# Moving the closing matmul results of three pieces from two PSUM banks into the four banks of the score tiles

## The chip, the cores and the metric

The kernel runs on the eight cores of one Trainium2 chip. Each core takes one row of the batch (1024 tokens of 128 channels); the cores do not exchange anything. The metric is the device time in microseconds of the slowest core. A core has five engines that run at the same time, each through its own list of instructions in order: TensorE (PE, with its weight loads as PEld), VectorE (DVE), ScalarE (ACT), GpSimd (POOL) and SyncE (SP), which here issues the DMAs. They meet through semaphores. TensorE writes its results into PSUM, which has eight banks of 512 float32 values in each partition; DVE and ACT read them from there.

## The reference

One transformer layer: attention with three kinds of heads, then a feed-forward net with ternary weights.

```python
x = x + layernorm(attn(layernorm(x)))   # 16 heads of 8 channels, rotary q and k, causal softmax:
                                        # 6 ordinary heads, 4 hyperbolic ones (1/(eps + arccosh distance)),
                                        # 6 with normalised q and k; then y @ proj_w.T + proj_b
x = x + layernorm(ffn(layernorm(x)))    # relu(x @ Wq1.T + b1) @ Wq2.T + b2, Wq = clip(round(W/(mean|W|+eps)))
```

All of it is float32, on an input of 8 x 1024 x 128.

## The kernel before, in words

The 1024 tokens of a core are eight blocks of 128. All work is cut into stages, and one list written out by hand (`ORDER`, read into `STAGES`) gives their order. Each engine walks through this one list and issues, in that order, its own share of every stage; what an engine finds for itself in a later stage it cannot pull ahead of an earlier one.

The attention computes scores of keys against queries (`fill`, TensorE into PSUM tile `psS`, two buffers of two banks each, so four banks), their exponentials (ScalarE, `Pt`), and weighted sums of values (`pv`, `h_pv`, into `psO`, two banks). Everything else that TensorE produces goes through the two banks of `psM`: these are the units of `IN_BANKS`. Unit number n of the list `UNITS` uses bank n modulo 2, and TensorE may start it only when unit n - 2 has been read out (`bank_free`, on the semaphores `misc_free`).

The end of the work is the closing of four pieces of tokens, `PIECES`: piece 0 is the first four blocks, piece 1 the next two, pieces 2 and 3 one block each. A piece p is closed by these stages:

- `yT` (L703): its attention output is transposed by TensorE; ACT (DVE for piece 0) copies it to `cT` in SBUF (L1005);
- `proj` (L818): the projection; DVE adds the bias (L1341), takes the layer norm's statistics (L1080, L1084), and ACT or POOL makes the reciprocal deviation (`vare_c`, `rstd_c`, L886 and L888 on ACT);
- `c_mid` (L1089, L1354): DVE normalises, adds the residual, takes the statistics of the second norm; ACT makes the deviation;
- `c_norm` (L1089) and `cT` (L703): DVE normalises, TensorE transposes, ACT copies out (L1005);
- `f1` (L831): first layer of the net, 512 columns of output a unit (piece 1 has two such units, pieces 2 and 3 one each); ACT reads a unit out with bias and relu into `qk` (L1013);
- `f2` (L840): second layer; DVE adds the bias (L1341) and takes statistics; `c_out` normalises, adds the residual (L1369), and SyncE stores the rows.

The list ends so, after the last score tile (`fill`):

```
... h_inv ot_h ot pv*2 oev yT hv proj h_pv oev_h h_exp ot h_exp ot_h oev h_pv
hv oev_h yT c_mid ot_h ot yT c_norm cT c_out proj*2 f1 c_mid*2 f1 cT*2 f1 c_norm*2 f2 f1 f2 c_out f2 c_out*2
```

Here `c_norm*2` of pieces 2 and 3 stands behind `cT*2`; the two lie on different engines and meet through the semaphore `ln_out`. The two units `f1` of piece 1 are called f1(1,0) and f1(1,2) below, after piece and first block of outputs; the other stages go by the piece, as cT(2), f1(2), f2(3). A float32 matmul stands as two instructions in the trace.

Of the kernel before, what the change touches and what calls it, by code (L numbers as in the profile page):

```python
# [19 lines left out]
HALF = T // 2  # L20
# [51 lines left out]
def step_units(step):  # L72

    return [(0, 4)] if span(step)[1] <= 256 else [(0, 2), (2, 4)]
# [21 lines left out]
def sums_before(g, c):  # L96

    return OUTS[int(g == HYP_GROUP)].index(sums(g, c)[0])


SUNITS = [(n, u) for n in range(NPOS) for u in step_units(POSITIONS[n][1])]
# [95 lines left out]
def in_order():  # L197
    left = {name: iter(stages) for name, stages in stages_by_kind().items()}
    stages = []
    for word in ORDER.split():  # L200
        name, _, count = word.partition("*")
        stages += [next(left[name]) for _ in range(int(count or 1))]
    assert all(next(rest, None) is None for rest in left.values())
    return stages


STAGES = in_order()
# [19 lines left out]
def count_before(u, name, groups=range(HYP_GROUP + 1)):  # L227

    return sum(v[0] == name and (len(v) < 3 or v[1] in groups) for v in STAGES[:STAGES.index(u)])
# [3 lines left out]
E_KINDS = ("xT", "qkv", "split")  # L233
HS = [u for u in STAGES if u[0] == "hs"]
DEVIATIONS = [("a_stats", 0), ("a_stats", 1)] + [(what, p) for p in range(len(PIECES)) for what in ("proj", "c_mid", "f2")]
IN_BANKS = ("hs", "ht", "max", "mth", "mb", "mts", "ot", "yT", "proj", "cT", "f1", "f2", "w_tot")
UNITS = [u for u in STAGES if u[0] in IN_BANKS]
UNIT_AT = {u: i for i, u in enumerate(UNITS)}
EUNITS = [u for u in STAGES if u[0] in E_KINDS]
E_AT = {u: i for i, u in enumerate(EUNITS)}  # L240
NE = 4
# [27 lines left out]
def build(nc, x, wqkv, wproj, bproj, curv, w1, b1, w2, b2, consts, out):  # L269
    with ExitStack() as ctx:  # L270
# [3 lines left out]
        def pb(name, shape, dt=F32):  # L274
            return ctx.enter_context(nc.psum_tensor(name, shape, dt))

        def sem(name):
            return ctx.enter_context(nc.semaphore(name))
# [92 lines left out]
        cT = xT[:, 0:HALF]  # L371
# [7 lines left out]
        psS = pb("psS", [P, 2, 2 * HALF])  # L379
# [31 lines left out]

        early_full = sem("early_full")
        early_free = [sem(f"early_free{i}") for i in range(NE)]
        misc_full = sem("misc_full")
        misc_free = [sem(f"misc_free{i}") for i in range(2)]
        s_full = sem("s_full")
        s_free = [sem(f"s_free{i}") for i in range(2)]
# [93 lines left out]
        def arguments_out(e, k):  # L511

            for u in [u for u in HS if u[1] == k][-2:]:
                evacuated(e, u)
# [39 lines left out]
        def reached(e, s, n):  # L554
            if n > 0:
                e.wait_ge(s, n)
# [6 lines left out]
        def misc(u, rows=P):  # L563
            if u in E_AT:
                n = E_AT[u] % NE
                return psS[0:rows, n // 2, HALF * (n % 2):HALF * (n % 2) + HALF]
            return psM[0:rows, UNIT_AT[u] % 2, :]

        def computed(e, u):
            if u in E_AT:  # L570
                e.wait_ge(early_full, E_AT[u] + 1)
            else:
                e.wait_ge(misc_full, UNIT_AT[u] + 1)

        def evacuated(e, u):
            if u in E_AT:
                e.wait_ge(early_free[E_AT[u] % NE], E_AT[u] // NE + 1)
            else:
                e.wait_ge(misc_free[UNIT_AT[u] % 2], UNIT_AT[u] // 2 + 1)

        def bank_free(e, u):
            if u in E_AT:
                reached(e, early_free[E_AT[u] % NE], E_AT[u] // NE)
            else:
                reached(e, misc_free[UNIT_AT[u] % 2], UNIT_AT[u] // 2)

        def filled(u):
            return early_full if u in E_AT else misc_full

        def freed(u):  # L590
            return early_free[E_AT[u] % NE] if u in E_AT else misc_free[UNIT_AT[u] % 2]

        def hyp_rows(e, u):
# [16 lines left out]
        def group_ready(e, g, c):  # L610

            if g == HYP_GROUP:
                for a in range(2):
                    for h in range(0, N_HYP, 2):
                        evacuated(e, ("ht", c, a, h))
                return
            b = [g in groups for groups in BUNDLES].index(True)
            for i in range(c + 1):
                e.wait_ge(bundle_loaded[b][i], N_LOAD)
            if g < len(STD_SETS):  # L620
                e.wait_ge(ones_in, N_ONES)
# [73 lines left out]
        def _(e):  # L695
            e.wait_ge(first_in, 3 * 16)

            def transposes(u, sources, rows=P, idm=ident):
                o = misc(u, rows)
                if idm is identb:  # L700
                    o = o.bitcast(BF16)
                for n, src in enumerate(sources):
                    last = nc.tensor.transpose(o[:, P * n:P * n + P], src, idm)  # L703
                last.then_inc(filled(u), 1)

            def fill(n, hr):

                g, st = POSITIONS[n]
                t0, w, diag = span(st)
                s = STEPS[st][1]  # L710
                i = S_AT[n, hr]
                reached(e, s_free[i % 2], i // 2)
                if i < 2:
                    for v in EUNITS[-NE:]:
                        evacuated(e, v)
                o = scores_of(i, hr[1] - hr[0], w)
                per = 1 if hr[1] - hr[0] == 2 else 2
                for h in range(0, hr[1] - hr[0], per):
                    for j in range(h, h + per):
                        slot = G * g + hr[0] + j  # L720
                        last = nc.tensor.matmul(o[:, j, :], keys(slot, s), queries(slot, t0, w),  # L721
                                                start=j == h, stop=not diag, skip_group_check=True)
                    if diag:
                        last = nc.tensor.matmul(o[:, h:h + per, 0:P], identb, mask_kq.unsqueeze(1).broadcast_to([P, per, P]),  # L724
                                                start=False, stop=True, skip_group_check=True)
                last.then_inc(s_full, 1)

            def weighted_sum(tile, g, st, done):

                t0, w, _ = span(st)  # L730
                c, s = STEPS[st]
                for h in range(G):
                    o = t0 - HALF * c
                    last = nc.tensor.matmul(psO[32 * h:32 * h + 32, int(g == HYP_GROUP), o:o + w],  # L734
                                            V[:, s, VW * (G * g + h):VW * (G * g + h) + 32], tile[:, h, 0:w],
                                            start=s == 0, stop=s >= HB * c, tile_position=(0, 32 * h),
                                            skip_group_check=True)
                last.then_inc(done, 1)

            def also_evacuated(u, v):  # L740
                evacuated(e, v)

            def unit(u):
# [64 lines left out]
                elif what == "yT":  # L808

                    first, nb = PIECES[u[1]]  # L810
                    also_evacuated(u, [v for v in UNITS if v[0] == "ot" and v[2] <= first < v[2] + v[3]][-1])
                    transposes(u, [yn[:, first + n, :] for n in range(nb)])
# [32 lines left out]
                    nc.tensor.matmul(misc(u)[:, 0:2], ones[:, :], wsum[:, :], start=True, stop=True).then_inc(filled(u), 1)  # L845

            for u in STAGES:
                if u[0] in IN_BANKS or u[0] in E_KINDS:
                    unit(u)
                if u[0] == "fill":  # L850
                    _, n, hr = u
                    g, st = POSITIONS[n]
                    c = STEPS[st][0]
                    if hr[0] == 0 and (n == 0 or (g, c) != (POSITIONS[n - 1][0], STEPS[POSITIONS[n - 1][1]][0])):
                        e.wait_ge(kb_set, 1)
                        group_ready(e, g, c)
                        if g < len(STD_SETS):
                            e.wait_ge(mrow_loaded[g][c], len(STD_SETS[g]) * 16)
                    fill(n, hr)
                if u[0] == "pv":  # L860
                    n = u[1]
                    g, st = POSITIONS[n]
                    for hr in step_units(st):

                        i = S_AT[n, hr]
                        e.wait_ge(s_free[i % 2], i // 2 + 1)

                    reached(e, oev_ready[0], max(count_before(u, "oev", range(HYP_GROUP)), sums_before(g, STEPS[st][0])))
                    weighted_sum(Pt[:, n % PR, :, :], g, st, pv_done)
                if u[0] == "h_pv":  # L870
                    k = u[1]
                    e.wait_ge(hp_ready, k + 1)

                    reached(e, oev_ready[1], max(count_before(u, "oev", [HYP_GROUP]), sums_before(HYP_GROUP, STEPS[k][0])))
                    weighted_sum(Rt[:, k % RR, :, :], HYP_GROUP, k, hpv_done)
# [641 lines left out]
```

## Time and profile before

| | us |
|---|---|
| time, three runs | 248.42, 248.45, 251.32 (median 248.45) |
| the profiled execution, its own time | 248.75 |
| its span (first to last instruction), slowest core | 247.0 |
| spans of the eight cores | 243.5 to 247.0 |
| busy in the span: PE, DVE, ACT, POOL | 176.5, 190.1, 196.3, 147.5 |

The span is that of core 0 in the profiled execution, and the execution's time stands 1.75 us above it. Busy times are sums over the whole span; the change touches only its end, so that the views of the last 27 us count.

### The profile page before, as it was taken

What the parts mean: (1) busy time and instruction counts of PE and PEld (TensorE: products, weight loads), DVE (VectorE), ACT (ScalarE), POOL (GpSimd) and SP (SyncE); (2) the same over time, 40 slices, a digit from 0 to 9 for tenths busy, and PEclk for the clock granted to TensorE, in tenths of its full rate; (3) what the DMA queues carried; (4) which work ended last, traced back from release to release, by engine and by line L of the source; (5) the groups of instructions that cost most, each with busy time, mean ns of one, the idle gap of its engine ahead of it and who ended that gap; (6) DMA issues with size and microseconds to landing.
All of it is one profiled execution on the core that took longest, in us unless ns stands there. A gap on an engine that the chain in (4) does not pass through costs nothing.

```text
span 247.0 us, 3781 instructions; the slowest of 8 cores (243.5 to 247.0 us)
## 1 busy us (share of the span) xinstructions
PE 176.5 (71%) x1108; PEld 82.6 (33%) x1122; DVE 190.1 (77%) x467; ACT 196.3 (79%) x225; POOL 147.5 (60%) x125
## 2 busy tenths in 40 slices
PE   0453824768689877778687788798639778985892
PEld 0323603224333422223233224232205222742591
DVE  3278999898989587997999899888867865349715
ACT  2486857697599897999999999999946999982632
POOL 8675080898658969795042559870890879682001
PEclk9995895556999999999999956999988999999578
DMA  3820144304104300000000000000000000000101
GB/s 81 238 8 7 53 134 128 102 3 172 52 2 112 82 0 0 3 0 0 5 0 0 5 0 1 0 3 0 0 3 3 0 0 3 0 4 0 42 0 44
DMA packets 6085, 7.97 MB, mean 32 GB/s; under 512 B 810, under 2 KB 5106, under 8 KB 5778
## 3 DMA queue, kind: packets, MB, share of 16 engines
q1 hardware_dynamic: 6066, 7.73, 11.0%
q8 instruction: 10, 0.16, 0.3%
q14 instruction: 9, 0.07, 0.1%
HBM read 5.56 MB, written 2.10 MB: 31 GB/s over the span
## 4 chain that ended last, share of the span: by engine, by line
DVE 40%; PE 37%; ACT 10%; issue 8%; DMA 3%; POOL 1%; SPq 1%; DVEq 0%; ACTq 0%; another core or an unknown queue 0%
DVE mx L1229 12%; PE psO L734 12%; PE psM L783 6%; PE psS L721 5%; ACT Pt L895 4%; DVE Rt L1114 4%; PE psM L703 3%; DVE Ut L1107 3%; PE psM L840 3%; DMA kc<-consts 3%; DVE early L1107 2%; PE psS L762 2%; PE psM L752 2%; DVE xn L1089 2%; DVE msp L1278 1%
## 5 line engine op out<-in xcount | busy, mean ns | idle before, releaser
L1229 DVE TENSOR_REDUCE mx<-psM 128x1 f32<-128x512 f32 (+4 forms) x96 | 59.3, 653 | 7.6 <-PE psM L787 3.9
L895 ACT ACTIVATE Pt<-psS 128x1024 f32<-128x1024 f32 (+2 forms) x60 | 53.6, 938 | 11.0 <-PE psS L724 8.0
L783 PE MATMUL psM<-KA,QA 128*128 128x512 bf16 (+3 forms) x114 | 35.6, 358 | 19.1 <-DVE mx L1229 11.6
L494 POOL TENSOR_TENSOR Rt<-Rt,Ut 128x2048 f32<-128x2048 f32 (+1 forms) x6 | 22.9, 3809 | 30.0 <-ACT Rt L907 30.0
L721 PE MATMUL psS<-QA,KA 128*128 128x512 bf16 (+3 forms) x139 | 35.4, 341 | 3.7 <-ACT Pt L895 2.9
L538 POOL TENSOR_TENSOR Rt<-Rt,mB 128x2048 f32<-128x2048 f32 (+3 forms) x10 | 33.5, 3348 | 5.2 <-DVE mB L1269 2.7
L734 PE MATMUL psO<-Pt,V 128*32 128x512 f32 (+3 forms) x288 | 28.9, 498 | 1.1 <-issue 0.5
L783 PEld LDWEIGHTS psM<-KA,QA 128*128 128x128 bf16 x120 | 10.8, 102 | 47.6 <-DVE mx L1229 31.2
L531 POOL TENSOR_SCALAR Rt<-Rt,rcv 128x512 f32<-128x512 f32 (+3 forms) x36 | 22.4, 622 | 4.8 <-ACT Rt L911 2.0
L494 POOL TENSOR_TENSOR Rt<-Rt,early 128x1536 f32<-128x1536 f32 (+2 forms) x6 | 18.5, 3088 | 9.2 <-ACT Rt L907 9.2
L721 PEld LDWEIGHTS psS<-QA,KA 128*128 128x128 bf16 x144 | 13.0, 100 | 22.8 <-ACT Pt L895 8.8
L752 PE MATMUL psM<-QA,KA 128*128 128x512 bf16 (+3 forms) x45 | 14.0, 367 | 8.9 <-DVE Rt L1114 5.0
L911 ACT ACTIVATE Rt<-Rt 128x2048 f32<-128x2048 f32 (+3 forms) x12 | 17.6, 1484 | 2.1 <-POOL Rt L494 2.1
L903 ACT ACTIVATE Rt<-Rt,negone 128x2048 f32<-128x2048 f32 (+3 forms) x12 | 18.9, 1574 | 0.0
L937 ACT ACTIVATE Rt<-Rt 128x2048 f32<-128x2048 f32 (+3 forms) x12 | 17.7, 1491 | 1.0 <-POOL Rt L1462 0.9
L930 ACT ACTIVATE Rt<-Rt 128x2048 f32<-128x2048 f32 (+3 forms) x12 | 17.7, 1482 | 0.0
L907 ACT ACTIVATE Rt<-Rt 128x2048 f32<-128x2048 f32 (+3 forms) x12 | 17.6, 1482 | 0.1
L724 PE MATMUL psS<-kb,identb 128*128 128x128 bf16 (+1 forms) x72 | 17.0, 242 | 0.4 <-ACT Pt L895 0.2
L1107 DVE TENSOR_SCALAR Ut<-psM 128x512 f32<-128x512 f32 x20 | 13.3, 685 | 4.4 <-PE psM L752 3.5
L1404 POOL TENSOR_TENSOR vare_c<-mv_c,epsln 128x4 f32<-128x4 f32 (+1 forms) x5 | 1.0, 199 | 25.7 <-DVE mv_c L1084 25.7
L787 PE MATMUL psM<-kb,identb 128*128 128x128 bf16 (+2 forms) x56 | 15.0, 268 | 0.6 <-DVE Ut L1107 0.6
L926 ACT ACTIVATE Rt<-Rt 128x2048 f32<-128x2048 f32 (+3 forms) x9 | 12.1, 1350 | 0.0
(165 smaller groups left out, 368.7 us busy)
## 6 DMA issues: line engine op xcount, KB each, us to landing
QA<-q_parts SPq DMA_DIRECT2D x6, 192.0 KB
KA<-k_parts SPq DMA_DIRECT2D x6, 192.0 KB
q_parts<-sp SPq DMA_DIRECT2D x2, 384.0 KB, 2.6
k_parts<-sp SPq DMA_DIRECT2D x2, 384.0 KB, 2.9
QA<-q_parts SPq DMA_DIRECT2D x6, 96.0 KB
KA<-k_parts SPq DMA_DIRECT2D x6, 96.0 KB
x<-x SPq DMA_DIRECT2D x2, 256.0 KB, 4.9
w_sb<-w SPq DMA_DIRECT2D x2, 256.0 KB, 7.3
```

The source lines that it names most:

```text
L494: engine.tensor_tensor(tile(k), tile(k), Ut[k % 2][:, :, 0:span(k)[1]], ALU.add).then_inc(pass_done_by, 1)
L531: last = engine.tensor_scalar(d, d, rcv[:, h:h + 1], EPS_HYP, ALU.mult, ALU.add)
L538: engine.tensor_tensor(tile(k), tile(k), mB[:, :, t0 - HALF * c:t0 - HALF * c + w], ALU.subtract).then_inc(sub_done[place("shift", k)], 1)
L721: last = nc.tensor.matmul(o[:, j, :], keys(slot, s), queries(slot, t0, w), start=j == h, stop=not diag, skip_group_check=True)
L734: last = nc.tensor.matmul(psO[32 * h:32 * h + 32, int(g == HYP_GROUP), o:o + w], V[:, s, VW * (G * g + h):VW * (G * g + h) + 32], tile[:, ...
L752: last = nc.tensor.matmul(misc(u)[:, w * h:w * h + w], keys(slot, STEPS[k][1]), queries(slot, t0, w), start=True, stop=True, skip_group_ch ...
L783: last = nc.tensor.matmul(o[:, s - s0, :], queries(s, P * tb, P), KA[:, kh, s, 0:kn], start=s == s0, stop=not diag, skip_group_check=True)
L895: nc.scalar.activation(Pt[:, n % PR, hr[0]:hr[1], 0:w], scores_of(i, hr[1] - hr[0], w), ACT.Exp).then_inc(s_free[i % 2], 1)
L903: nc.scalar.activation(tile(k), tile(k), ACT.Ln, bias=negone[:, :]).then_inc(h_ln, 1)
L930: nc.scalar.activation(tile(k), tile(k), ACT.Exp, scale=-1.0).then_inc(score_ready, 1)
L1107: last = nc.vector.tensor_scalar(x, score, ARG_MIN, None, ALU.max)
L1229: nc.vector.tensor_reduce(mx[:, kh, i0:i0 + ns, tb], misc(u)[:, 0:ns * kn].rearrange("p (s k) -> p s k", s=ns), AX.X, ALU.max if s0 < N_ST ...
```

## The change

Of the closing units (`yT`, `proj`, `cT`, `f1`, `f2`), those of pieces 1, 2 and 3 leave the two banks of `psM`. There are 16 of them (`LUNITS`), numbered in the order of the list, and number n uses bank n modulo 4 of the four banks of `psS`. In front of the first four, TensorE waits until ACT has read all score tiles out (both semaphores `s_free` at their last value); any other waits until late unit n - 4 has been read out. They have a semaphore of their own for "computed" (`late_full`) and four for "read out" (`late_free`). The units of piece 0 and all others stay in `psM`, where now only they are counted. No stage changes its place in the list, its engine or its shape.

```diff
-UNITS = [u for u in STAGES if u[0] in IN_BANKS]
+CLOSING = ("yT", "proj", "cT", "f1", "f2")
+
+def late(u):
+    return u[0] in CLOSING and u[1] > 0
+
+def in_banks(u):
+    return u[0] in IN_BANKS and not late(u)
+
+UNITS = [u for u in STAGES if in_banks(u)]
+LUNITS = [u for u in STAGES if late(u)]
+L_AT = {u: i for i, u in enumerate(LUNITS)}
...
+        late_full = sem("late_full")
+        late_free = [sem(f"late_free{i}") for i in range(NE)]
...
         def misc(u, rows=P):
...
+            if late(u):
+                n = L_AT[u] % NE
+                return psS[0:rows, n // 2, HALF * (n % 2):HALF * (n % 2) + HALF]
...
         def computed(e, u):
...
+            elif late(u):
+                e.wait_ge(late_full, L_AT[u] + 1)
...
         def evacuated(e, u):
...
+            elif late(u):
+                e.wait_ge(late_free[L_AT[u] % NE], L_AT[u] // NE + 1)
...
         def bank_free(e, u):
...
+            elif late(u):
+                if L_AT[u] >= NE:
+                    evacuated(e, LUNITS[L_AT[u] - NE])
+                else:
+                    for i in range(2):
+                        e.wait_ge(s_free[i], len(SUNITS[i::2]))
```

The functions `filled` and `freed` return the new semaphores for a late unit, and TensorE's loop over the list takes late units as before.

## Rows read from the trace of the kernel before

**Rows 1.** Cores view: span and mean granted TensorE clock of single cores.

```profile
core 0: 247.0 us, clock 0.885
core 1: 243.5 us, clock 0.893
...
core 6: 244.6 us, clock 0.889
```

**Rows 2.** Chain of waits, core 0, its end: start us, us, what ran.

```profile
221.75 0.43 DVE xn L1341
...
233.30 0.30 ACT vare_c L886
...
233.74 0.83 ACT qk L1013 x2
...
234.61 0.48 PE psM L703
235.09 1.78 PE psM L831 x8
...
239.16 0.91 PE psM L831 x8
...
240.42 1.15 ACT qk L1013 x4
241.58 0.14 issue
241.71 1.14 PE psM L840 x8
```

**Rows 3.** Timeline, TensorE of core 0: start, us, what; idle before and releaser in brackets.

```profile
224.26 0.30 PE L703 MATMUL psM<-kc,yn 128*128 128x128 f32 x1 [0.17 <-DVE yn L1314]
...
227.10 0.30 PE L703 MATMUL psM<-kc,yn 128*128 128x128 f32 x1 [1.79 <-DVE yn L1314]
...
228.16 1.53 PE L818 MATMUL psM<-wp_sb,xT 128*128 128x128 f32 x4
229.57 3.78 PE L831 MATMUL psM<-xT,w_sb 128*128 128x256 f32 x8
233.64 0.45 PE L703 MATMUL psM<-kc,xn 128*128 128x128 f32 x1 [0.29 <-DVE xn L1089]
234.61 0.48 PE L703 MATMUL psM<-kc,xn 128*128 128x128 f32 x1 [0.52 <-ACT qk L1013]
234.88 1.99 PE L831 MATMUL psM<-xT,w_sb 128*128 128x128 f32 x8
```

**Rows 4.** Timeline, VectorE of core 0.

```profile
229.23 0.28 DVE L1341 TENSOR_TENSOR xn<-psM,bp_sb 128x128 f32<-128x128 f32 x1
...
233.86 0.35 DVE L1089 TENSOR_SCALAR xn<-x,mv_c,rstd_c 128x128 f32<-128x128 f32 x1 [0.37 <-ACT rstd_c L888]
```

**Rows 5.** Timeline, ScalarE of core 0.

```profile
228.46 0.38 ACT L1005 ACTIVATE xT<-psM 128x256 f32<-128x256 f32 x1 [0.68 <-PE psM L703]
...
231.74 0.84 ACT L1013 ACTIVATE qk<-psM,b_sb 128x256 f32<-128x256 f32 x2 [0.26 <-PE psM L831]
...
234.45 0.28 ACT L1005 ACTIVATE xT<-psM 128x128 f32<-128x128 f32 x1
```

**Rows 6.** Timeline, TensorE of core 3: f1 of piece 1, cT(2), cT(3).

```profile
228.70 2.78 PE L831 MATMUL psM<-xT,w_sb 128*128 128x256 f32 x8
232.76 0.30 PE L703 MATMUL psM<-kc,xn 128*128 128x128 f32 x1 [1.29 <-DVE xn L1089]
233.74 0.48 PE L703 MATMUL psM<-kc,xn 128*128 128x128 f32 x1 [0.67 <-ACT qk L1013]
```

**Rows 7.** Timeline, TensorE of core 1: f1(2) and f2(3).

```profile
232.76 1.13 PE L831 MATMUL psM<-xT,w_sb 128*128 128x128 f32 x8
...
238.24 1.13 PE L840 MATMUL psM<-w_sb,qk 128*128 128x128 f32 x8 [0.77 <-ACT qk L1013]
```

**Rows 8.** Stretch of core 0: length, busy time of each engine, granted clock, DMA share, GB/s.

```profile
227.60:237.60 10.00, 8.97 (x29) 7.02 (x30) 5.59 (x21) 5.09 (x19) 0.00 (x0) 0.50 0.09 26
```

More of the change, by code:

```diff
@@ L587, in filled @@
         def filled(u):
-            return early_full if u in E_AT else misc_full
+            return early_full if u in E_AT else late_full if late(u) else misc_full
         def freed(u):
+            if late(u):
+                return late_free[L_AT[u] % NE]
             return early_free[E_AT[u] % NE] if u in E_AT else misc_free[UNIT_AT[u] % 2]
@@ L847, in _ @@
             for u in STAGES:
-                if u[0] in IN_BANKS or u[0] in E_KINDS:
+                if in_banks(u) or late(u) or u[0] in E_KINDS:
                     unit(u)
```

## The prediction, made before the change was run

> **What bounds the kernel now.** No unit ahead of the first late one, yT(1), changes its bank or its place, so everything up to there stays, and only the closing of pieces 1 to 3 is to be judged. I read the cores view first: core 0 sets the time with 247.0 us, and other cores end up to 3.5 us earlier [rows 1]. Then I followed the chain of waits of core 0 from yT(1) to the end. The reader is to see that it is three stretches in a row [rows 2]: from 221.75 to 233.30 it is on DVE almost without a gap (bias, statistics, normalising of proj(1), then of pieces 2 and 3), from 233.30 to 234.57 on ACT (the last deviation, then the read-out of f1(1,2)), and from 234.61 to 241.71 on TensorE, with one read-out by ACT in between (240.42, f1(3)). A bank that comes free earlier helps only where a link of this chain is a wait for a bank. In the DVE stretch there is none. So I went through TensorE's timeline and asked of each wait whether a bank or data ended it [rows 3], and took the other side of each wait from the timelines of DVE and ACT [rows 4, 5].
>
> The three times before are 248.42, 248.45 and 251.32; the profiled execution took 248.75 for its span of 247.0. The sum below is made against 248.75, and what it gives is then taken off the median of 248.45, which lies 0.30 lower.
>
> **The change part by part.** No instruction that computes is added or removed; what changes is what sixteen units wait for.
>
> **Units up to cT(1).** yT(1) and proj(1) now wait for all score tiles to be read out. The last two `pv` stages stand ahead of them in the list and wait for the same two counts, so this ends nothing later. It costs one wait more in front of each of the first four late units. For yT(2) and yT(3) TensorE idles 0.17 and 1.79 us for data anyway [rows 3], which hides it; proj(1) waits for ACT's copy. Only yT(1) has no such cover. No row shows the price of a wait that is already met; the nearest is a gap called "issue", up to 0.14 us [rows 2], and a gain has no reason here. I take 0, as the wait can be met while the matmuls ahead still run, and keep 0.14 for the range. yT(3) still waits for the division of the last attention output on DVE, which the banks don't touch.
>
> **proj(3), f1(1,0), f1(1,2).** Before, proj(3) shared a bank with cT(1) and had to let ACT read that out, until 228.46 + 0.38 = 228.84 [rows 5]. f1(1,0) shared one with proj(2), which DVE, busy with the end of piece 0, came to read only at 229.23 and for 0.28 us, until 229.51 [rows 4]; f1 began at 229.57 [rows 3]. Now proj(3) follows proj(2) at once, and f1(1,0) needs only the data of cT(1), there at 228.84. proj(2) starts at 228.16 [rows 3], and proj(2) and proj(3) are four instructions. At this clock an instruction of that size takes 1.78 / 8 = 0.22 us [rows 2], so they end at about 229.05. f1 of piece 1 so starts about 0.5 us earlier and ends at 232.85 instead of 229.57 + 3.78 = 233.35.
>
> Who gains from that? The read-out of f1(1,0) on ACT (231.74 before [rows 5]) may start up to 0.5 us earlier. But f1(1,2) is read out behind the deviations of c_mid(2) and c_mid(3) in ACT's list. The last of these begins at 233.30, when the DVE stretch delivers it, and the read-out follows at 233.74 and ends at 234.57 [rows 2]; f1 had been done by 233.35. So it stays at 233.74. Another core makes the trial for us: on core 3, f1 of piece 1 ran 2.78 us and ended at 231.48, 1.28 us ahead of cT(2); on core 0 it ended 0.29 us ahead of it. Yet cT(3) follows cT(2) by 0.98 us on core 3 and by 0.97 us on core 0 [rows 3, 6]. A whole microsecond on f1 bought nothing. I take 0 for this part; its far end is the full 0.5 us.
>
> **cT(2), cT(3), f1(2).** cT(2) at 233.64 came 0.29 us after TensorE fell idle, on DVE's data [rows 3]: it doesn't move. cT(3) waited for a bank, the one that held f1(1,2), until 234.57, and started at 234.61. This is the one bank wait on the chain. Its data was there at 233.86 + 0.35 = 234.21 [rows 4], so it can now start at 234.25, 0.36 us earlier. But what counts is f1(2), next on TensorE, which needs cT(2) copied out; ACT does that behind f1(1,2), from 234.45 for 0.28 us, until 234.73 [rows 5]. With the same 0.04 us to the next start, f1(2) starts at about 234.78, against 234.88 before [rows 3]. That is 0.1 us. The far ends are 0 and, counted from the chain's 235.09 [rows 2], 0.3 us.
>
> **f1(2) to the store.** From there TensorE works through f1(2), f2(1), f1(3) and f2(2) without a wait for a bank, and f2(3) waits for ACT's read-out of f1(3), which is data (0.77 us on core 1; the chain of core 0 goes the same way) [rows 2, 7]. More banks change nothing. The stores and the DVE steps behind move along.
>
> **Sum.** 0 (waits) + 0 (f1 of piece 1) - 0.1 (f1(2)) = -0.1: 248.65 on the profiled execution's scale, 248.35 on that of the median; I say 248.3. A measurement of this kernel can tell about 2% from no change, some 5 us, and no term here comes near that.
>
> **The rivals.** First, **every bank wait is saved in full**: 0.5 us in front of f1 and 0.36 us at cT(3), together 0.9, which gives 247.5. It needs an order on ACT that lets f1(1,2) out early; core 3 speaks against it [rows 6].
>
> Second, **the clock helps**. In the closing, core 0 runs at a granted clock of 0.50, that is at 1.2 of 2.4 GHz, from 227.6 to 237.6, after a stretch in which TensorE had long holes [rows 3, 8]. Core 1 ran f1(2) in 1.13 us where core 0 took 1.99, and from the start of f1(2) to that of f2(3) core 1 took 238.24 - 232.76 = 5.48 us and core 0 241.71 - 234.88 = 6.83 [rows 2, 3, 7]. If f1 coming closer behind proj raises the clock earlier on all cores that are now late, 1.35 us are won: 248.35 - 1.35 = 247.0. Against it: core 3 shows that an early rise can be followed by a late fall (f1 there was quick, but cT(3) took the 0.48 us that it takes on core 0 [rows 3, 6]), and the slowest of eight cores needs only one that misses it.
>
> Third, **slower: the clock stays low longer**. f1 of piece 1 now ends earlier, while f1(2) starts as late as ever, so the hole in front of f1(2) grows from 234.88 - 233.35 = 1.5 us to 234.78 - 232.85 = 1.9 (two short transposes lie in it). If that keeps the clock at half, it costs 1.35 us on cores that are now quick here; core 6 would come to 244.6 + 1.35 = 246.0 [rows 1], which is still under core 0. It decides only if core 0 itself stays at half through f1(3): the 32 instructions of f1(2), f2(1) and f1(3) at 0.2225 us would end at 235.09 + 7.12 = 242.2 instead of 239.16 + 0.91 = 240.1 [rows 2], 2.1 us later, and with f2(3) also at half, 8 x (0.2225 - 0.1138) = 0.9 us more: 250.4 to 251.4. Against it: TensorE is busy without a hole from f1(2) on, and core 0 did rise in there. The Trainium skill ("TensorE: Matmul & The Clock Gate", section "A second HAM failure mode: psum-queue depth-cycling") tells of a kernel whose going round through PSUM banks let TensorE idle briefly and often, so that its clock went up and down between the two levels. By that rule the change, which goes round through four banks, would end like this rival; in the trace so far the clock falls after holes that data makes [rows 3, 8], whichever bank is next.
>
> Fourth, **nothing moves, or the new waits show**: 248.45 to 248.6. This includes the change not doing what it says for time, because read-outs keep their order on ACT and DVE whatever bank they read.
>
> **How the numbers follow.** Forecast (248.3, between 248.0 and 248.5): 0.62. All waits saved (247.5): 0.10. Clock helps (247.0): 0.08. Clock stays low (250.4 to 251.4): 0.10. Nothing moves: 0.10. The range from 247.0 to 249.2 leaves out only the third rival; its lower end is that of the second, and its upper end is the fourth rival's 248.6 with the spread of undisturbed executions, 248.75 against 248.42, laid on twice. Over 2% faster would need under 243.5 and slower over 253.4; no case goes there, and I keep 0.01 and 0.02 for what I haven't seen.
>
> **What would show it.** In the changed profile, f1 of piece 1 should start about 0.9 us after proj(2) instead of 1.4, ACT's read-out of f1(1,2) should still follow the deviation of c_mid(3), cT(3) should come about 0.6 us behind cT(2) instead of 0.97, and f1(2) should start just behind ACT's copy of cT(2), about 1.15 us after the start of cT(2). Wrong would be: f1(1,2) read out ahead of that deviation, f2(3) starting without a wait for ACT, or a slowest core whose granted clock in f2(1) and f1(3) is another than here.

## The result and the profile after

The changed kernel took 249.07 us and the kernel before 248.74 (medians of twelve executions each), and the ratio comes out as 1.0055, with a 95% interval of 1.0029 to 1.0081. Five of the twelve executions of either kernel lie at 251.3 to 251.9 (in those of the changed kernel a single core is some 3 us late), and the ratio counts four of them for the changed kernel and none for before (249.69 / 248.26 = 1.0058), while the seven others of each have means of 248.63 and 248.26, 0.37 us or 0.15% apart. Those seven scatter by 0.4 to 0.5 us (standard deviation), so that a loss of 0.4 us is the likely reading of the time of the slowest core, but not a settled one; the gain of 0.1 us that was forecast does not show. The profiled execution of the changed kernel took 248.50 us for a span of 246.7.

Because the time is that of the slowest of eight cores, and the cores reach the closing at different times, the effect shows better core by core. Three rows of the cores view answer to [rows 1]:

```profile
core 1: 246.6 us, clock 0.887
...
core 4: 246.3 us, clock 0.887
core 5: 246.7 us, clock 0.887
```

Before, spans reached from 243.5 to 247.0; now from 245.3 to 246.7. In the executions that the ratio counts, 1 of 88 core spans of the changed kernel is under 245 us, and the middle one (the median, called the middle span below, and always taken from the executions that a ratio counts) is 246.3. In four later comparisons the middle span of the kernel before was 244.4 to 244.9. A core in the middle lost about 1 us between the two profiled executions, and 1.4 us or more by these middle spans; the slowest hardly anything. Where it went is in the chain of waits of core 5, now the slowest (start us, us, what), which answers to [rows 2]:

```profile
219.46 0.38 PE psS L734 x2
...
219.92 0.39 ACT xT L1036
220.32 0.25 issue
220.56 0.70 PE psS L849 x4
...
232.81 0.30 ACT vare_c L917
...
233.61 0.47 ACT qk L1044
234.07 0.17 ACT xT L1036
234.25 0.09 issue
234.34 1.33 PE psS L862 x8
235.67 3.21 PE psS L871 x16
238.89 0.91 PE psS L862 x8
...
240.16 1.15 ACT qk L1044 x4
...
241.44 1.14 PE psS L871 x8
```

The three stretches are the same: DVE until 232.8, ACT until 234.2, then TensorE. cT(3) is gone from the chain, and f1(2) now waits for ACT's copy of cT(2) (L1036), as forecast. Two things are new. Between ACT's copy of yT(1) and proj(1) (L849) there is a gap of 0.25 us, where core 0 before had 0.10. And f2(1) (L871, 16 instructions) takes 3.21 us. TensorE's timeline of core 5 answers to [rows 3]:

```profile
227.68 1.06 PE L849 MATMUL psS<-wp_sb,xT 128*128 128x128 f32 x4
228.54 3.50 PE L862 MATMUL psS<-xT,w_sb 128*128 128x256 f32 x8
233.16 0.30 PE L734 MATMUL psS<-kc,xn 128*128 128x128 f32 x1 [1.12 <-DVE xn L1120]
233.87 0.30 PE L734 MATMUL psS<-kc,xn 128*128 128x128 f32 x1 [0.41 <-DVE xn L1120]
234.34 1.33 PE L862 MATMUL psS<-xT,w_sb 128*128 128x128 f32 x8 [0.17 <-ACT xT L1036]
235.47 3.42 PE L871 MATMUL psS<-w_sb,qk 128*128 128x128 f32 x16
```

f1 of piece 1 starts 0.86 us after proj(2), not 1.4; cT(3) follows cT(2) by 0.71 us, not 0.97; both bank waits are gone. But TensorE now idles longer in front of cT(2): 1.12 us on core 5 and up to 2.06 on the others, where the kernel before had 0.28 to 1.30; and 0.41 and 0.17 behind it. The stretches of core 5 show what goes with this (length, busy time of PE, PEld, DVE, ACT, POOL, then the granted clock, where 1.00 is 2.4 GHz and 0.50 is 1.2):

```profile
227.70:231.20 3.50, 3.50 (x12) 2.97 (x12) 3.12 (x12) 1.58 (x6) 0.00 (x0) 0.50 0.25 75
231.60:235.00 3.40, 1.70 (x10) 0.97 (x9) 1.59 (x7) 2.21 (x9) 0.00 (x0) 0.98 0.00 0
235.20:238.30 3.10, 3.10 (x17) 3.10 (x16) 0.00 (x0) 1.14 (x4) 0.00 (x0) 0.50 0.00 0
239.00:242.00 3.00, 2.23 (x20) 2.07 (x20) 2.24 (x10) 1.46 (x6) 0.89 (x2) 1.00 0.01 3
```

After f1 at half clock the clock rises; the hole comes, in which TensorE works 1.70 of 3.40 us; and just when f2(1) begins, with not a moment idle, the clock is down again. Core 1 of the kernel before is the other case:

```profile
228.00:231.50 3.50, 3.29 (x8) 2.03 (x7) 2.96 (x13) 2.48 (x9) 0.00 (x0) 0.50 0.26 75
232.60:235.50 2.90, 2.90 (x25) 2.85 (x26) 0.00 (x0) 1.49 (x6) 0.00 (x0) 1.00 0.00 0
235.50:239.40 3.90, 3.10 (x26) 2.74 (x24) 2.85 (x11) 1.64 (x6) 0.89 (x2) 1.00 0.01 2
```

There f1 ended close in front of cT(2), the clock rose and stayed up. The four late cores of the kernel before were late in two ways. On cores 0 and 5 the clock had not risen yet: it stayed at 0.50 from 227.6 until past 237.5 (core 0: [rows 8]). On cores 3 and 4 it rose during f1 and fell again across holes of 1.29 and 1.30 us, as in this view of core 3:

```profile
227.00:230.00 3.00, 2.89 (x9) 2.19 (x9) 2.69 (x11) 0.89 (x3) 0.00 (x0) 0.50 0.18 55
230.50:233.50 3.00, 1.28 (x6) 0.67 (x4) 2.16 (x9) 2.39 (x9) 0.00 (x0) 1.00 0.00 0
234.00:237.00 3.00, 3.00 (x15) 3.00 (x15) 0.00 (x0) 1.18 (x5) 0.00 (x0) 0.50 0.00 0
```

In the changed kernel this fall comes on all eight cores. Core 4 is among the worst of the changed kernel: f2(1) wholly at half clock, and the start of f1(3) too (TensorE's timeline):

```profile
234.67 3.62 PE L871 MATMUL psS<-w_sb,qk 128*128 128x128 f32 x16
238.08 1.30 PE L862 MATMUL psS<-xT,w_sb 128*128 128x128 f32 x8
```

### The profile page after: what moved, and what is told of

Read it like the earlier page. It is cut to its first block, busy times and chain, and to the rows that moved or that the text cites. A ratio compares the mean times of both kernels' runs of the same rounds, so it can differ in the third digit from the quotient of the medians.

```text
span 246.7 us, 3796 instructions; the slowest of 8 cores (245.3 to 246.7 us)
## 1 busy us (share of the span) xinstructions
PE 177.7 (72%) x1122; PEld 83.8 (34%) x1122; DVE 190.4 (77%) x467; ACT 196.0 (79%) x225; POOL 147.5 (60%) x125
## 4 chain that ended last, share of the span: by engine, by line
DVE 42%; PE 37%; ACT 11%; issue 7%; DMA 1%; POOL 1%; DVEq 0%; ACTq 0%
DVE mx L1260 13%; PE psO L765 12%; PE psM L814 5%; PE psS L752 5%; ACT Pt L926 4%; DVE Rt L1145 4%; DVE Ut L1138 3%; PE psM L734 3%; DVE early L1138 2%; DVE xn L1120 2%; PE psM L783 2%; PE psS L871 2%; PE psS L793 2%; DVE mB L1300 1%; PE psM L871 1%
## 5 line engine op out<-in xcount | busy, mean ns | idle before, releaser
L814 PE MATMUL psM<-KA,QA 128*128 128x512 bf16 (+3 forms) x120 | 37.3, 354 | 20.2 <-DVE mx L1260 12.1
L752 PE MATMUL psS<-QA,KA 128*128 128x512 bf16 (+3 forms) x144 | 37.0, 345 | 2.9 <-ACT Pt L926 2.9
L783 PE MATMUL psM<-QA,KA 128*128 128x512 bf16 (+3 forms) x48 | 14.9, 366 | 9.1 <-DVE Rt L1145 5.2
L755 PE MATMUL psS<-kb,identb 128*128 128x128 bf16 (+1 forms) x72 | 17.7, 250 | 0.0
L1435 POOL TENSOR_TENSOR vare_c<-mv_c,epsln 128x4 f32<-128x4 f32 (+1 forms) x5 | 1.0, 199 | 27.3 <-DVE mv_c L1115 27.3
L818 PE MATMUL psM<-kb,identb 128*128 128x128 bf16 (+2 forms) x56 | 14.6, 260 | 0.0
```

The lines of the kernel that those rows point to most:

```text
L783: last = nc.tensor.matmul(misc(u)[:, w * h:w * h + w], keys(slot, STEPS[k][1]), queries(slot, t0, w), start=True, stop=True, skip_group_ch ...
L814: last = nc.tensor.matmul(o[:, s - s0, :], queries(s, P * tb, P), KA[:, kh, s, 0:kn], start=s == s0, stop=not diag, skip_group_check=True)
```

## The experiments

The theories were these. **Clock**: f1 of piece 1, freed from its bank wait, ends earlier while cT(2) comes as late as ever; the longer hole costs TensorE its clock in f1(2) and f2(1), now on all eight cores where four were late before. **Waits**: the two waits for the score tiles in front of the first late units cost time on the chain. A third possibility is that the four banks themselves are slower.

The table takes TensorE's timeline of all eight cores of the profiled execution of each kernel, and counts from the start of yT(1), in us; in brackets on how many cores. This leaves out how late a core reaches the closing, which scatters by several us in every kernel.

| kernel | proj(1) | f1(1,0) | f1(2) | f1(2) to f2(3) | end of span |
|---|---|---|---|---|---|
| before | 1.02 | 9.54 to 9.58 | 14.80 to 14.87 | 5.5 (4), 6.8 to 7.1 (4) | 25.5 to 25.6 (4), 27.0 to 27.1 (4) |
| changed | 1.17 | 9.15 to 9.25 | 14.95 to 15.06 | 6.7 to 7.1 (6), 8.2 (2) | 26.9 to 27.3 (6), 28.4 to 28.5 (2) |
| e1, no wait for scores | 0.97 | 8.74 to 9.17 | 14.77 to 14.96 | 5.5 (1), 6.8 to 7.1 (5), 8.1 to 8.2 (2) | 25.5 (1), 26.9 to 27.1 (5), 28.3 to 28.5 (2) |
| e2, f1 held | 1.17 | 9.89 to 10.01 | 14.94 to 15.06 | 5.5 (7), 7.5 (1) | 25.6 to 25.8 (7), 27.7 (1) |
| e5, held, no wait | 0.97 | 9.72 to 9.95 | 14.77 to 15.00 | 5.5 (5), 7.0 to 7.1 (3) | 25.5 to 25.7 (5), 27.0 to 27.1 (3) |
| e3, changed, 20 fillers | 1.17 | 8.82 to 8.85 | 14.94 to 14.98 | 5.5 (5), 7.1 (3) | 25.6 to 25.7 (5), 27.3 to 27.4 (3) |
| e4, before, 20 fillers | 1.02 | 9.54 to 9.56 | 14.79 to 15.53 | 5.5 (8) | 25.5 to 25.6 (7), 26.3 (1) |
| e12, no wait, 4 fillers | 0.97 | 8.73 to 9.05 | 14.77 to 14.85 | 5.5 (8) | 25.5 to 25.6 (8) |
| e13, one wait, 4 fillers | 1.02 | 8.92 to 9.16 | 14.79 to 14.96 | 5.5 (8) | 25.5 to 25.7 (8) |
| e14, both waits, 4 fillers | 1.17 | 9.10 to 9.21 | 14.94 to 15.01 | 5.5 (8) | 25.6 to 25.8 (8) |

The ratios of time to the kernel before, given with each, have wide intervals; the verdicts below rest on the table, one execution of eight cores for each kernel, and a ratio whose interval holds 1 decides nothing.

The granted clock, taken in stretches of 0.5 us on every core, sorts the late ones. It falls between the end of f1 of piece 1 and that of f2(1) on 2 cores before, on 8 in the changed kernel, on 6 in e1 and 3 in e3, and on none in e2, e4, e5, e12, e13 and e14. The other late cores (0 and 5 before, one each in e1 and e2, three in e5) had not risen from an earlier low by then: core 7 of e2 stood at 0.50 from 226.0 to 238.4.

**e1: without the waits for the score tiles.**

```diff
                 if L_AT[u] >= NE:
                     evacuated(e, LUNITS[L_AT[u] - NE])
-                else:
-                    for i in range(2):
-                        e.wait_ge(s_free[i], len(SUNITS[i::2]))
```

> The changed kernel without the two waits for the score tiles in front of the first four late units (the last two pv stages stand ahead of them and wait for the same counts). Wait theory: the time between the start of yT(1) and that of proj(1), 1.17 us after the change and 1.02 before, goes back to 1.02, and cT(2) starts 13.6 us after yT(1) as before instead of 13.8; if the waits are the whole loss, the time is that of the kernel before. Clock theory: 1.02 may come back too, but from the start of f1(2) to that of f2(3) all eight cores still need 6.7 to 8.2 us (before: 5.47 on four cores, 6.8 to 7.1 on the others), and the time falls by 0.15 us at most.

Ratio 1.0041 (0.9958 to 1.0124); the middle span is 246.15, against 244.4 of before in the same comparison. The waits cost more than forecast: proj(1) starts 0.97 us after yT(1), 0.20 earlier than with them, and hard behind ACT's copy (chain of core 0):

```profile
223.02 0.39 ACT xT L1033
223.41 0.04 issue
223.46 0.60 PE psS L846 x3
```

Yet seven of eight cores still take 6.8 us or more from f1(2) to f2(3). The waits are a part, and not the main one.

**e2: f1(1,0) held back**, until DVE has read proj(2) out, as the shared bank had it.

```diff
                     also_evacuated(u, ("cT", p))
+                    if u == ("f1", 1, 0, 2):
+                        also_evacuated(u, ("proj", 2))
```

> The changed kernel with one wait more: f1(1,0) starts only when DVE has read proj(2) out, as the shared bank forced it to before. Clock theory: f1 of piece 1 starts 1.9 us after cT(1) instead of 1.3, the hole in front of cT(2) shrinks to that of before, and some of the eight cores again need only 5.5 us from f1(2) to f2(3); the slowest core gains about 0.3 us on the changed kernel. Wait theory: the start of f1 doesn't matter, all cores keep 6.7 us or more or scatter as they like, and the time stays that of the changed kernel.

Ratio 1.0012 (0.9890 to 1.0134). Adding a wait makes seven of eight cores take 5.5 us. TensorE of core 1:

```profile
228.88 3.75 PE L864 MATMUL psS<-xT,w_sb 128*128 128x256 f32 x8 [0.55 <-DVE xn L1374]
232.81 0.45 PE L734 MATMUL psS<-kc,xn 128*128 128x128 f32 x1 [0.18 <-DVE xn L1122]
...
233.94 1.13 PE L864 MATMUL psS<-xT,w_sb 128*128 128x128 f32 x8 [0.17 <-ACT xT L1038]
234.90 1.95 PE L873 MATMUL psS<-w_sb,qk 128*128 128x128 f32 x16
```

f1 ends 0.18 us ahead of cT(2), and f2(1) takes 1.95 us instead of 3.42. So the start of f1 decides whether the clock falls across the hole. The late core 7 had a hole of 0.17 us and no such fall; its clock was low from before. The same four banks are in use, so they are not slow in themselves. The gain of 0.3 us that was expected for the slowest core does not show in the ratio.

**e3 and e4: fillers in both kernels.** A filler is a matmul whose result nobody reads:

```diff
+            WARM = {("yT", 1): 2, ("proj", 1): 1, ("ot", 0, 6, 1): 1, ("ot", 0, 7, 1): 7, ("f1", 1, 2, 2): 8, ("cT", 2): 1}
...
+            def warm(u):
+                o = psS[:, 1, HALF:2 * HALF] if u in WARM_S else psO[:, 0, :]
+                for _ in range(WARM[u]):
+                    nc.tensor.matmul(o, identb, kb[:, 0:HALF], start=True, stop=True, skip_group_check=True)
...
+                if u in WARM:
+                    warm(u)
```

`WARM_S` holds the first three of these units.

> The changed kernel with 20 matmuls more on TensorE whose result nobody reads (bf16, 128x512, into a free bank): 2 behind yT(1), 1 behind proj(1), 1 behind ot(6), 7 behind the last ot, 8 behind f1(1,2), 1 behind cT(2), each group in a hole in which TensorE waits. Clock theory: the granted clock stays at 1.00 through the closing, f1(2) to f2(3) takes 5.5 us on all cores, and the slowest core ends about 1.3 us earlier, near 247.3. Rival (the low clock is not what makes the cores late, or the matmuls get in the way): no gain, or a loss of up to 20 x 0.22 = 4.4 us where they stand in front of work that is ready.

> The kernel before with the same 20 matmuls in the same places. Clock theory: it gains on the kernel before less than the filled changed kernel gains on the changed one, since fewer cores were at half clock; with the clock equal in both, what is left between this and the filled changed kernel is the change itself, which by the prediction's terms is -0.1 us and with the wait at proj(1) +0.05. Wait theory: the changed kernel's loss is still there between the two filled ones, 0.3 us or more.

Ratios 1.0019 (0.9938 to 1.0101) and 0.9979 (0.9814 to 1.0143). In the kernel before, the fillers brought all eight cores to 5.5 us; on one core they stood in the way of cT(2), by 1.2 us. In the changed kernel three cores stayed at 7.1, and the slowest core did not come near 247.3 (the five executions counted have a mean of 249.4), both against the forecast. Core 1 is one of the three:

```profile
227.76 1.97 PE L862 MATMUL psS<-xT,w_sb 128*128 128x256 f32 x8
229.56 1.89 PE L883 MATMUL psO<-kb,identb 128*128 128x512 bf16 x8
232.70 0.30 PE L734 MATMUL psS<-kc,xn 128*128 128x128 f32 x1 [1.25 <-DVE xn L1130]
...
235.12 3.31 PE L871 MATMUL psS<-w_sb,qk 128*128 128x128 f32 x16
```

The early fillers kept f1 at full clock, so f1 ended sooner still, and even behind 8 fillers 1.25 us of hole were left in front of cT(2). A higher clock in f1 works against itself in the same way as its earlier start. The five other cores have the same hole of 1.24 or 1.25 us and no fall; what sets them apart from the three was not found.

**e5: both cures together**, the edits of e1 and e2.

> The changed kernel with both cures: no wait for the score tiles, and f1(1,0) held until proj(2) has been read out. If clock and waits are the whole difference: f1(2) starts 14.8 us after yT(1), f1(2) to f2(3) takes 5.5 us on most cores, yT(1) to the end 25.5 us on most, and the middle one of all core spans is that of the kernel before (about 244.8) or 0.2 under it, not that of the changed kernel (246.25). If something else in the four banks costs time, it stays above 245.5.

Ratio 1.0045 (0.9988 to 1.0102); the middle span is 244.5, against 244.8 of before in the same comparison. f1(2) and the spread of the cores are those of before, as expected of four banks that cost and bring nothing. The three late cores have holes of 0.17 us and no fall; their clock rose only at 237 or later.

**e12: fillers in one hole only**: the edit of e1, and `WARM = {("f1", 1, 2, 2): 4}`.

> The changed kernel without the waits for the score tiles and with 4 matmuls that nobody reads behind f1(1,2) alone, in the hole in front of cT(2). It asks which hole lowers the clock of f1(2) and f2(1). If it is the hole that the change made longer, this one: f1(2) to f2(3) takes 5.5 us on most cores, and the middle of all core spans falls from 246.2 to about 244.8. If the clock is already lost in the earlier holes, behind the last ot and yT(3): 6.8 us or more on most cores, as without them.

Ratio 1.0010 (0.9933 to 1.0088); the middle span is 244.3, against 244.9 of before. All eight cores take 5.47 or 5.48 us. TensorE of core 1:

```profile
230.65 1.03 PE L880 MATMUL psO<-kb,identb 128*128 128x512 bf16 x4
232.45 0.30 PE L731 MATMUL psS<-kc,xn 128*128 128x128 f32 x1 [0.78 <-DVE xn L1127]
...
234.60 1.95 PE L868 MATMUL psS<-w_sb,qk 128*128 128x128 f32 x16
```

Four matmuls, 1 us of work that nobody needs, in the hole that the change made longer, and f2(1) runs at full clock everywhere. No core's clock falls behind f1, against six in e1, so this is the hole that matters for the fall.

**e13 and e14: the waits by themselves**, with the clock cured by the same 4 fillers. e13 keeps one of the two waits, e14 both.

```diff
-                    for i in range(2):
-                        e.wait_ge(s_free[i], len(SUNITS[i::2]))
+                    e.wait_ge(s_free[1], len(SUNITS[1::2]))
```

> The changed kernel with the 4 matmuls behind f1(1,2) that cure the clock, and with one of the two waits for the score tiles in front of the first four late units instead of both. If every wait costs alike, proj(1) starts about 1.07 us after yT(1) (0.97 without, 1.17 with both); if one wait more than before is what costs, 1.02 as in the kernel before, which also had one wait for a bank there.

> The changed kernel as it is, both waits, with the same 4 matmuls. What is left is the waits alone. Wait theory in its strong form: they make the closing as long as the changed kernel's. Clock theory: f1(2) to f2(3) takes 5.5 us on all cores, yT(1) to the end 25.65 us, which is 0.17 more than the 25.5 without the waits and 1.3 to 2.9 less than the changed kernel.

Ratios 0.9974 (0.9929 to 1.0019) and 0.9965 (0.9900 to 1.0029); middle spans 244.3 and 244.7, against 244.9 of before. One wait puts proj(1) at 1.02, two at 1.17: the first costs 0.05 us, the second 0.15. The first does not reach cT(2) (13.61 us after yT(1) in e1, 13.62 in most cores of e13), the second does (13.77 in e14). Why the second costs more was not tried. With the clock cured, the changed kernel with both its waits ends 25.6 to 25.8 us after yT(1) on all eight cores.

**e6 to e11: does the chain allow more?** e6 is the kernel before with c_out(0) moved; e7 and e8 have a first new order with two and with four banks, e11 and e9 a second one; e10 is e9 with 16 fillers. e8 to e10 have the edit of e1.

```diff
-hv oev_h yT c_mid ot_h ot yT c_norm cT c_out proj*2 f1 c_mid*2 f1 cT*2 f1 c_norm*2 f2 f1 f2 c_out f2 c_out*2
e6:
+hv oev_h yT c_mid ot_h ot yT c_norm cT proj*2 f1 c_mid*2 f1 cT*2 f1 c_norm*2 c_out f2 f1 f2 c_out f2 c_out*2
e7, e8:
+hv oev_h yT c_mid ot_h ot proj yT c_norm cT proj f1 c_mid f1 c_mid cT*2 f1*2 c_norm*2 c_out f2*2 c_out f2 c_out*2
e9, e10, e11:
+hv oev_h yT c_mid ot_h ot proj yT c_norm cT proj c_mid f1 c_mid f1 cT*2 f1*2 c_norm*2 c_out f2*3 c_out*3
```

> The kernel before, its two banks, with the one stage c_out(0) moved in the list from in front of proj(2) to behind c_norm(3); DVE is idle there for 5 us. It tests the prediction's first claim, that DVE's list bounds the closing from proj(1) to c_norm(3): c_out(0) is 1.8 us of DVE in it. If so, DVE reads proj(2) at 228.75 instead of 229.23 (TensorE is then the bound), cT(2) comes 0.5 to 1.0 us earlier relative to yT(1) (13.1 or less instead of 13.6). If banks or ACT are the bound, cT(2) stays at 13.6. f1 starts earlier too; by the clock theory the hole in front of f1(2) does not grow, as cT(2) moves along.

> The kernel before, its two banks, with a new order of the closing: proj(2) ahead of yT(3), c_out(0) behind c_norm(3), f1(1,2) between c_mid(2) and c_mid(3), f1(3) ahead of f2(1). By the chain it should take 1.5 to 3 us off the stretch from yT(1) to the end, less what the two banks then make TensorE wait (f2(1) behind the read-out of f1(2), f2(2) behind that of f1(3): up to 1.2 us). If the banks were the bound all along, less than 1 us.

> The changed kernel without the waits for the score tiles, with the same new order. If the four banks are worth something once the order lets TensorE use them: yT(1) to the end falls by 1 us or more against the two banks in the same order, to about 23 us on cores with a high clock. If they are worth nothing in either order: the same as with two banks. Clock theory: f1(1) again ends early, so some cores at half clock in f1(2) and f2(1) are possible and would show as 1.4 us more.

> The changed kernel without the waits for the score tiles, in a second new order. The first one let ACT read f1(1,0) and f1(1,2) out ahead of deviations that DVE waits for, and let c_out(1) stand ahead of f2(3) on DVE. Now c_mid(2) and c_mid(3) come ahead of f1(1,0) and f1(1,2) in the list, f1(3) stays ahead of f2(1), all f2 come ahead of c_out(1). By the chain: f1(2) starts 14.0 us after yT(1) (14.8 in the given order), the end 23.5 to 24.5 us after yT(1) where the clock is high, 1 to 2 us under the best cores of before. If the middle of all core spans stays above 244.8, the chain was read wrong.

> The same with 16 matmuls whose result nobody reads, in the holes of TensorE (2 behind yT(1), 1 behind proj(1), 1 behind ot(6), 5 behind proj(2), 2 behind yT(3), 4 behind f1(1,2), 1 behind cT(2)). Clock theory: every core then ends within 0.5 us of the best core of the run without them, relative to yT(1). Rival: the order alone fills the holes enough, and these only stand in the way (up to 0.5 us later).

> The kernel before, its two banks, in the same second order. With two banks f2(1) must wait until ACT has read f1(2) out, and f2(2) for f1(3), which with f1(3) ahead of f2(1) can't hide behind matmuls: 1 us or more later at the end than with four banks. If the banks are worth nothing, both end alike.

| kernel | end of span after yT(1) | ratio of time to before |
|---|---|---|
| e6 | 25.3 to 25.5 (3), 26.7 to 26.8 (5) | 0.9982 (0.9949 to 1.0014) |
| e7, two banks | 27.7 to 28.5 (8) | 1.0069 (1.0030 to 1.0107) |
| e8, four banks | 26.2 to 26.8 (6), 28.0 (2) | 1.0014 (0.9977 to 1.0051) |
| e11, two banks | 26.3 to 26.7 (7), 27.3 (1) | 1.0006 (0.9974 to 1.0039) |
| e9, four banks | 24.7 (2), 25.3 (3), 26.9 to 27.0 (3) | 0.9923 (0.9852 to 0.9994) |
| e10, four banks, fillers | 24.6 to 24.7 (8) | 0.9945 (0.9864 to 1.0026) |

e6 brought cT(2) forward by 0.1 to 0.35 us only, less than expected: with c_out(0) out of the way DVE waits for proj(2) (1.27 us on core 0), and the chain goes through cT(1) and proj(2) on TensorE there. e7 and e8 missed: ACT's read-out of f1(1,0) and f1(1,2) came in front of deviations that DVE waits for, and c_out(1) in front of f2(3). With that mended, e9 against e11 shows what the four banks are worth once the order uses them, 1.0 to 1.7 us on the better cores (though e9 reached 24.7 at best, not the 23.5 to 24.5 expected, and on six of its cores f1(2) starts at 14.6 instead of 14.0); and e10 ends within 0.1 us of 24.6 on all eight cores, 0.9 us under the best core of before and 2.5 under the worst. Its middle span is 243.6, and that of e9 244.55, against 244.9 of before in the same comparison. A gain in the time of the slowest core is settled for neither: the interval of e10 holds 1, and that of e9 ends at 0.9994 only because two executions of before at 250.9 and 251.0 count in it (without these, 248.05 against 248.49).

## Why the prediction was wrong

**The bank waits, as forecast.** cT(3) is freed and gains little, since f1(2) waits for ACT's copy of cT(2). In e1, where the waits are away, f1(2) starts at 14.77 to 14.79 on five of the seven cores that run it at half clock, as core 0 did before at 14.87: 0.08 us, where 0.1 was said (the two others start proj(2) 0.2 us late already). On the one core of e1 with a high clock there, nothing: 14.80 before, 14.79 in e1. f1's early start was passed on to nobody by way of data, and f1(1,2) is still read out behind the deviation of c_mid(3).

**"It costs one wait more ... proj(1) waits for ACT's copy. I take 0": wrong by 0.15 us.** The copy takes 0.39 us and did not cover the wait: behind its end TensorE now stands 0.25 us, against 0.04 in e1. The kernel before had a row that warned of it, which the prediction passed over when it took the longest such gap to be 0.14 us; it is in the chain of core 0, with ACT's copy from 220.55 for 0.38 us inside the gap:

```profile
220.08 0.37 PE psM L703 x2
220.45 0.58 issue
221.03 0.70 PE psM L818 x4
```

proj(1) stands ahead of the DVE stretch of the chain, so that the loss moves all behind it: cT(2) comes 13.78 us after yT(1) instead of 13.62. yT(1), which was thought to have no cover, lost nothing: it starts 0.84 or 0.85 us after the weighted sums ahead of it on all cores of both kernels. The upper end of 0.14 was just short of the loss.

**"A whole microsecond on f1 bought nothing. I take 0 for this part": the step that failed.** Core 3 was read rightly: an early end of f1 doesn't bring cT(3) forward. It was not read to the end: on core 3 the clock had fallen again by cT(3), as the second rival says itself, and with f1(2) and f2(1) it belongs to the four late cores. An early end of f1 has a price, and the term that stood at 0 had it wrong: f1(2) to f2(3) takes 6.7 to 8.2 us on all eight cores, 1.2 to 2.7 more than the 5.5 on the four quick cores before. The fillers and the held f1 show that the longer hole in front of cT(2) brings it. The sign of being wrong that the prediction named last came: on the slowest core f2(1) ran at 0.50 for 3.1 us and more, where core 0 had risen in it.

The third rival came nearest, with a chance of 0.10, and was put aside because it would hit only cores that had time to spare. It had the clock stay low; in fact it rises in f1 or at its end and falls anew. Its own bound, the clock low through all of f1(3), was more than what came: at the worst, f2(1) and the first part of f1(3). Why the slowest core shows so little of the price is argued and not shown: before, it was picked among four with a long tail, now among eight. In the two profiles it goes from 27.0 us behind yT(1) to 27.3, and the two cores with 28.4 and 28.5 had reached yT(1) first, at 217.8.

So the sum has the right term of -0.1 us, one of +0.15 where 0 stood, and a clock term of +1.2 to +2.7 us on the cores that were quick. What the slowest core's time shows of the last is about 0.3 by difference (0.37 + 0.1 - 0.15), an estimate no surer than the 0.37. The range held the time (249.07, under its end of 249.2), by luck as far as the mechanism goes: the slowest core was a late one already. The sign was wrong.

**The skill, weighed again.** The Trainium skill ("TensorE: Matmul & The Clock Gate", section "A second HAM failure mode: psum-queue depth-cycling") lets going round through banks bring the clock down by small idle times. Its outcome, a clock that goes up and down, is what came. The runs tell it from the way: e2, e5, e12, e13 and e14 go round through the same four banks, and on no core does the clock fall behind f1; for that fall it is the one hole in front of cT(2) that counts.

## What to carry to other kernels

A wait that costs nothing may still be worth something: it can hold work back to where it keeps TensorE busy. Before taking one away, ask where the work goes and what hole opens behind it, and look at the granted clock of the work behind the hole on all cores, not on the slowest alone. More buffers pay only with an order that uses them; in the same order, 16 units in four banks were worth 0.1 us at most here.

## What the runs showed of the hardware

- The clock can be low in work that has no idle time itself (0.50 is 1.2 GHz): on core 5 of the changed kernel f2(1) ran at a granted 0.50, fully busy, behind a stretch with idle times of 1.12, 0.41 and 0.17 us.
- 4 matmuls that nobody reads, about 1 us, in the hole in front of cT(2) were enough for a high clock in f1(2) and f2(1) on all eight cores (e12, e13, e14), while 20 of them, 8 in this hole and 12 in others, did it on five of eight (e3). Each is one execution.
- Two waits that are already met, in front of a late unit, delayed proj(1) by 0.20 us (0.97 against 1.17 in e1 and the changed kernel), one by 0.05 (1.02 in e13), although TensorE had a copy of 0.39 us to wait for there.
